# A rank-32 correction folded into the feed-forward weight of an eight-core attention block

### Which function is being tuned?

```python
out = _local_attn(split(x @ Wq + bq), split(x @ Wk + bk), split(x @ Wv + bv))
x = _layernorm(x + out @ Wo + bo)
base = jnp.einsum('bsd,od->bso', x, W) + b                    # W: 1024 x 1024
correction = jnp.einsum('bsr,or->bso', jnp.einsum('bsd,dr->bsr', x, V_r), C)   # r = 32
x = _layernorm(x + base + correction)
```

### What does the change do?

The two stages of the correction leave the loop, and `post_C1` starts its own accumulation. In the setup V_r and C are transposed in fp32 to `vrt` and `cmt` (32 x 1024, kept in the second buffer of x until then). Every 128 x 128 block of the feed-forward weight is transposed by an fp32 matmul with an fp32 identity, and a second fp32 matmul adds the product of V_r and C in the same bank, before ScalarE casts the sum to bf16. The tensors `vr`, `ct` and `xr` go, `identf` comes.

```diff
...
-        for ci in range(NCH):
-            w_toks.append(load_cast(i, vr_h[ci * 128:(ci + 1) * 128, :],
-                                    vr[:, ci, :], "ve" if i % 2 else "ac"))
-            i += 1
+        vrt = x_sb[0:32, 1, 0, :]
+        cmt = x_sb[0:32, 1, 1, :]
+        for src_h, dst, bank, bres in [(vr_h, vrt, p0, R["p0"]),
+                                       (cm_h, cmt, p1, R["p1"])]:
+            for c in range(NCH):
+                buf, res = stg[i % 2]
+                tok = kb.emit("sy", lambda e, s=src_h[c * 128:(c + 1) * 128, :], b=buf:
+                              e.dma_start(out=b[:, 0:32], in_=s), waits=res.wr(),
+                              inc=f"di{i % 2}", n=16)
+                res.did_wr(tok)
+                tok = kb.emit("pe", lambda e, b=buf, pb=bank: e.transpose(
+                    pb[0:32, 0:128], b[:, 0:32], identf[:]),
+                    waits=res.rd() + R["identf"].rd() + bres.wr(), inc="pe")
+                res.did_rd(tok)
+                bres.did_wr(tok)
+                tok = kb.emit("ve", lambda e, c=c, d=dst, pb=bank: e.tensor_copy(
+                    out=d[:, c * 128:(c + 1) * 128], in_=pb[0:32, 0:128]),
+                    waits=bres.rd(), inc="ve")
+                bres.did_rd(tok)
+                i += 1
+        lowrank_tok = tok
         for oc in range(NCH):
             buf, res = stg[i % 2]
             tok = kb.emit("sy", lambda e, s=wf_h[oc * 128:(oc + 1) * 128, :], b=buf:
                           e.dma_start(out=b[:], in_=s), waits=res.wr(),
                           inc=f"di{i % 2}", n=16)
             res.did_wr(tok)
-            tok = kb.emit("ve", lambda e, b=buf: e.tensor_copy(out=xb[:, 0, :], in_=b[:]),
-                          waits=res.rd() + R["xb0"].wr(), inc="ve")
-            res.did_rd(tok)
-            R["xb0"].did_wr(tok)
-            p0bf = p0[:].bitcast(BF16)
-            fns = [
-                (lambda e, ci=ci, pb=p0bf: e.transpose(
-                    pb[0:128, ci * 128:(ci + 1) * 128],
-                    xb[:, 0, ci * 128:(ci + 1) * 128], ident[:]))
-                for ci in range(NCH)]
-            tok = kb.group("pe", fns,
-                           waits=R["xb0"].rd() + R["ident"].rd() + R["p0"].wr(),
-                           inc="pe")
-            R["xb0"].did_rd(tok)
-            R["p0"].did_wr(tok)
-            tok = kb.emit("ac", lambda e, oc=oc, pb=p0bf: e.activation(
-                wt[:, :, oc * 128:(oc + 1) * 128],
-                pb[0:128, 0:1024].rearrange("p (c f) -> p c f", c=NCH), AF.Copy),
-                waits=R["p0"].rd(), inc="ac")
-            R["p0"].did_rd(tok)
-            w_toks.append(tok)
-            i += 1
-        for oc in range(NCH):
-            buf, res = stg[i % 2]
-            tok = kb.emit("sy", lambda e, s=cm_h[oc * 128:(oc + 1) * 128, :], b=buf:
-                          e.dma_start(out=b[:, 0:32], in_=s), waits=res.wr(),
-                          inc=f"di{i % 2}", n=16)
-            res.did_wr(tok)
-            tok = kb.emit("ve", lambda e, b=buf: e.tensor_copy(
-                out=xb[:, 0, 0:32], in_=b[:, 0:32]),
-                waits=res.rd() + R["xb0"].wr(), inc="ve")
-            res.did_rd(tok)
-            R["xb0"].did_wr(tok)
-            p1bf = p1[:].bitcast(BF16)
-            tok = kb.emit("pe", lambda e, pb=p1bf: e.transpose(
-                pb[0:32, 0:128], xb[:, 0, 0:32], ident[:]),
-                waits=R["xb0"].rd() + R["ident"].rd() + R["p1"].wr(), inc="pe")
-            R["xb0"].did_rd(tok)
-            R["p1"].did_wr(tok)
-            tok = kb.emit("ac", lambda e, oc=oc, pb=p1bf: e.activation(
-                ct[:, oc * 128:(oc + 1) * 128], pb[0:32, 0:128], AF.Copy),
-                waits=R["p1"].rd(), inc="ac")
-            R["p1"].did_rd(tok)
-            w_toks.append(tok)
+            for half in range(2):
+                bank = p0 if half == 0 else p1
+                bres = R["p0"] if half == 0 else R["p1"]
+                fns = []
+                for c4 in range(4):
+                    ci = half * 4 + c4
+                    fns.append(lambda e, ci=ci, c4=c4, b=buf, pb=bank: e.matmul(
+                        pb[:, c4 * 128:(c4 + 1) * 128],
+                        b[:, ci * 128:(ci + 1) * 128], identf[:],
+                        start=True, stop=False))
+                    fns.append(lambda e, ci=ci, c4=c4, pb=bank, oc=oc: e.matmul(
+                        pb[:, c4 * 128:(c4 + 1) * 128],
+                        vrt[:, ci * 128:(ci + 1) * 128],
+                        cmt[:, oc * 128:(oc + 1) * 128],
+                        start=False, stop=True))
+                tok = kb.group("pe", fns, waits=res.rd() + R["identf"].rd()
+                               + bres.wr() + [lowrank_tok], inc="pe")
+                res.did_rd(tok)
+                bres.did_wr(tok)
+                tok = kb.emit("ac", lambda e, oc=oc, pb=bank, h=half: e.activation(
+                    wt[:, h * 4:(h + 1) * 4, oc * 128:(oc + 1) * 128],
+                    pb[:].rearrange("p (c f) -> p c f", c=4), AF.Copy),
+                    waits=bres.rd(), inc="ac")
+                bres.did_rd(tok)
+                w_toks.append(tok)
             i += 1
...
         load_x(0)
+        R["x1"].did_rd(("pe", kb.cnt["pe"]))
...
-        def post_XR(gi):
-            pw = gi % 2
-            bi = 0
-            x2fm_r = R[f"x2fm_{pw}"]
-            s0res = R[f"s{bi}"]
-            fns = [(lambda e, ci=ci, pw=pw, bi=bi: e.matmul(
-                ps[bi][0:32, 128:256], vr[:, ci, :], x2fm[:, pw, ci, :],
-                start=(ci == 0), stop=(ci == NCH - 1))) for ci in range(NCH)]
-            tok = kb.group("pe", fns, waits=x2fm_r.rd() + s0res.wr(), inc="pe")
-            x2fm_r.did_rd(tok)
-            s0res.did_wr(tok)
-            tok = kb.emit("ve", lambda e, bi=bi: e.tensor_copy(
-                out=xr[:], in_=ps[bi][0:32, 128:256]),
-                waits=s0res.rd() + R["xr"].wr(), inc="ve")
-            s0res.did_rd(tok)
-            R["xr"].did_wr(tok)
...
-        def post_CORR(gi):
-            for half in range(2):
-                bank = p0 if half == 0 else p1
-                bres = R["p0"] if half == 0 else R["p1"]
-                tok = kb.emit("pe", lambda e, b=bank, h=half: e.matmul(
-                    b[:], xr[:], ct[:, h * 512:(h + 1) * 512],
-                    start=True, stop=False),
-                    waits=R["xr"].rd() + bres.wr(), inc="pe")
-                R["xr"].did_rd(tok)
-                bres.did_wr(tok)
...
                     b[:], x2fm[:, pw, ci, :], wt[:, ci, h * 512:(h + 1) * 512],
-                    start=False, stop=(ci == NCH - 1))) for ci in range(NCH)]
+                    start=(ci == 0), stop=(ci == NCH - 1))) for ci in range(NCH)]
...
-            if gi - 2 >= 0 and PHASE >= 4:
-                post_XR(gi - 2)
             if gi - 1 >= 0 and gi - 1 < NW and PHASE >= 4:
                 post_A2(gi - 1)
...
-            if gi - 2 >= 0 and PHASE >= 4:
-                post_CORR(gi - 2)
...
```

More of the change, by code:

```diff
@@ L136, in build_program @@
     wt = S("wt", [128, NCH, D], BF16)
-    vr = S("vr", [128, NCH, 32], BF16)
-    ct = S("ct", [32, D], BF16)
     bqc = S("bqc", [128, NCH], F32)
@@ L147, in build_program @@
     ident = S("ident", [128, 128], BF16)
+    identf = S("identf", [128, 128], F32)
     m01 = S("m01", [128, 128], BF16)
@@ L169, in build_program @@
     x2fm = S("x2fm", [128, 2, NCH, W], BF16)
-    xr = S("xr", [32, 128], BF16)
     outb = S("outb", [128, D], F32)
@@ L196, in build_program @@
           "vprev", "ao", "aofm", "r16", "y1", "y2",
-          "x2_0", "x2_1", "x2b_0", "x2b_1", "x2fm_0", "x2fm_1", "xr",
+          "x2_0", "x2_1", "x2b_0", "x2b_1", "x2fm_0", "x2fm_1",
           "u0", "u1", "p0", "p1", "stgA", "stgB", "stgC",
-          "cols1", "cols2", "ident", "m01", "ones"]}
+          "cols1", "cols2", "ident", "identf", "m01", "ones"]}
     for i in range(4):
@@ L214, in build_program @@
         R["ident"].did_wr(t)
+        t = kb.emit("gp", lambda e: e.memset(identf[:], 0.0), inc="gp")
+        t = kb.emit("gp", lambda e: e.affine_select(
+            out=identf[:], in_=identf[:], compare_op=ALU.not_equal, fill=1.0,
+            base=0, pattern=[[-1, 128]], channel_multiplier=1),
+            waits=[t], inc="gp")
+        R["identf"].did_wr(t)
         t = kb.emit("gp", lambda e: e.memset(m01[:], 0.0), inc="gp")
```

### What does the profiler show before the change?

One profiled execution on the slowest core, in us unless ns is written; L12 is line 12 of the kernel. 1 busy time (PEld: TensorE's weight loads), 2 busy tenths in 40 slices (PEclk: granted clock), 3 DMA queues, 4 the chain that ended last, 5 costly groups with the idle time before them and its releaser, 6 DMA issues.

```text
span 2374.2 us, 37168 instructions; the slowest of 8 cores (2352.8 to 2374.2 us)
## 1 busy us (share of the span) xinstructions
PE 1763.9 (74%) x12733; PEld 907.2 (38%) x12924; DVE 803.8 (34%) x1902; ACT 855.2 (36%) x1381; POOL 419.6 (18%) x297
## 2 busy tenths in 40 slices
PE   0117696878879697887879787887969787887965
PEld 0003344444444343444434343444434443444432
DVE  1112333434333333424333433434333343423332
ACT  2200414244342524334242424335252424334253
POOL 0010112112121212111031212211131211211111
PEclk9978788888979797888979788897879888887977
DMA  6521111102011111101111110101111110201000
GB/s 190 166 50 42 28 45 31 60 16 66 19 36 45 43 48 29 62 14 38 40 45 45 35 56 27 64 11 35 45 46 45 32 58 17 74 11 36 10 19 36
DMA packets 111294, 107.60 MB, mean 45 GB/s; under 512 B 89602, under 2 KB 89602, under 8 KB 111108
## 3 DMA queue, kind: packets, MB, share of 16 engines
q1 hardware_dynamic: 101892, 71.66, 10.6%
q0 software_dynamic: 9216, 33.56, 3.6%
HBM read 54.81 MB, written 33.55 MB: 37 GB/s over the span
## 4 chain that ended last, share of the span: by engine, by line
PE 62%; ACT 15%; DVE 9%; issue 6%; DMA 5%; SPq 2%; ACTq 1%; DVEq 0%; POOL 0%; POOLq 0%
PE p L394 12%; PE p L488 11%; PE p L649 10%; PE ps L649 10%; ACT ep L733 8%; PE ps L671 5%; PE p L671 5%; DVE y L454 4%; ACT aofm L544 3%; PE u L813 3%; PE ps L426 2%; ACT outb L581 2%; PE u L769 2%; DVE y L514 2%; SPq L605 2%
## 5 line engine op out<-in xcount | busy, mean ns | idle before, releaser
L712 PE MATMUL ps<-qfm,kfm 64*128 64x128 bf16 x1792 | 177.3, 253 | 222.2 <-ACT ep L733 218.8
L544 ACT ACTIVATE aofm<-y 128x1024 bf16<-128x1024 f32 x128 | 135.3, 1057 | 569.7 <-DVE y L454 412.7
L526 POOL DMA_DIRECT2D out<-outb x64 | 36.7, 573 | 1663.1 <-DVE x2fm L414 1610.9
L733 ACT ACTIVATE ep<-ps 128x512 bf16<-128x512 f32 x496 | 296.1, 597 | 83.3 <-PE ps L712 8.4
L488 PE MATMUL p<-wt,x2fm 128*128 128x512 bf16 x961 | 302.4, 484 | 8.8 <-issue 6.8
L394 PE MATMUL p<-wo,aofm 128*128 128x512 bf16 x960 | 287.3, 465 | 18.4 <-issue 18.3
L681 ACT CAST v_sb<-p 128x512 bf16<-128x512 f32 x64 | 37.5, 585 | 556.1 <-PE p L671 556.1
L712 PEld LDWEIGHTS ps<-qfm,kfm 64*128 64x128 bf16 x1792 | 109.2, 107 | 271.1 <-issue 266.3
L488 PEld LDWEIGHTS p<-wt,x2fm 128*128 128x128 bf16 x1024 | 119.0, 121 | 174.4 <-issue 120.1
L432 DVE CAST xr<-ps 32x128 bf16<-32x128 f32 x64 | 17.8, 279 | 494.4 <-PE ps L426 494.4
L394 PEld LDWEIGHTS p<-wo,aofm 128*128 128x128 bf16 x1024 | 113.9, 117 | 175.9 <-issue 114.4
(11 more groups left out here) (90 smaller groups left out, 2085.9 us busy)
## 6 DMA issues: line engine op xcount, KB each, us to landing
x_sb<-x SPq DMA_DIRECT2D x16, 2048.0 KB, 9.3
out<-outb POOLq DMA_DIRECT2D x64, 512.0 KB, 3.1
xfm<-xb SPq DMA_TRANSPOSE x512, 2.3
y<-Wq SPq DMA_DIRECT2D x8, 512.0 KB, 4.5
y<-Wk SPq DMA_DIRECT2D x8, 512.0 KB, 4.1
y<-Wv SPq DMA_DIRECT2D x8, 512.0 KB, 4.1
y<-Wo SPq DMA_DIRECT2D x8, 512.0 KB, 4.2
y<-Wf SPq DMA_DIRECT2D x8, 512.0 KB, 4.3
```

What stands on the lines that cost most here:

```text
L544: tok = kb.emit("ac", lambda e: e.activation(aofm[:].rearrange("p c f -> p (c f)"), ybuf[:], AF.Square, accum_out=cols[:, C_VAR:C_VAR + 1] ...
L712: e.matmul(b[:, r:r + 128], ks, qs, start=True, stop=True))
L733: tok = kb.emit("ac", lambda e, b=bank, g=g: e.activation(ep[:, g, :], b[:], AF.Exp, scale=0.125), waits=bres.rd() + eres.wr(), inc="ac")
```

### How fast was the old version?

| | |
|---|---|
| time, median of 3 | 2363.27 us (2362.22 to 2363.33) |
| profiled execution | span 2374.2 us, the slowest of 8 cores (2352.8 to 2374.2) |
| TensorE matmul busy | 1763.9 us, 74% |
| TensorE weight load busy | 907.2 us, 38% |
| VectorE busy | 803.8 us, 34% |
| ScalarE busy | 855.2 us, 36% |
| GpSimd busy | 419.6 us, 18% |
| correction, second stage (L475) | 128 matmuls, 51.2 us; idle before them 112.2 us |
| feed-forward matmuls (L488) | 302.4 us; idle before them 8.8 us |
| start of the first projection (L649) | 193.01 us |

### Faster or slower?

Run time went down by 2.9%.

The changed kernel takes 2293.35 us (median of 3, 2292.35 to 2294.45) against 2363.27 us. The ratio is 0.9705, with a 95% interval from 0.9686 to 0.9724: 70 us faster.

What follows compares the result with a forecast made beforehand. The prediction took TensorE's queue order, with its waits for VectorE and ScalarE, to matter more than its 74% busy share. 2363 - 129 (loop) + 20 (setup) = 2254 us, leaned down to 2248, range 2205 to 2300.

Steps and rivals of the forecast that it cites:

- That the loop gains, and how much: All 64 windows of the loop: 91 us from 48 windows plus 38 us from 16, 129 us less.
- The second stage blocks the attention-value matmuls: Correction matmuls wait for VectorE to empty both banks; without them the attention-value matmuls start about 1.9 us earlier.
- What that is worth: Window end, soon set by VectorE: the last addition starts near 1223.5 instead of 1225.44, 1.9 us in 48 windows.
- The first stage: Rank-32 product before the output projection: starting that 0.95 us earlier gains only about 0.4 us, because of the half clock.
- The two kinds of window: Gain of 1.9 us in 48 windows, and 2.35 us in the 16 leading into projections, where TensorE goes on directly.
- The setup: Fp32 fold of the feed-forward weight: 5 to 7 us a block, about 15 us more; with transposes 20, tail to 60.
- The fp32 transposes: In the setup, transposing V_r and C in fp32: 5 us more.
- what the prediction leaned below its sum: Forecast of 2248 us against a sum of 2254, since a shorter gap may keep TensorE's clock up.
- The way to the other side: Loop hands TensorE time back to ScalarE's exponentials and normalizations, only setup is added: about 2385 us; slower had chance 0.04.

### Why was the prediction right, and which terms were off?

The main cause of the measured 70 us is that two small stages of the correction stood in TensorE's queue on the path that sets the length of a window. With both left out of the loop and the old setup kept, the kernel took 127.0 us less; putting the fp32 fold into the setup took 54.5 of them back. Of the loop's gain, 64.9 us came with the second small stage alone, and 63.6 of these with that stage only moved behind the attention-value matmuls: it had to wait for VectorE to empty two banks, and made those matmuls wait too. So this half is a matter of the order in the queue. The other half is the first small stage's own time on TensorE: 56.4 us came with that stage alone.

- **That the loop gains, and how much.** The prediction summed 129 us for the loop; the traces show 127.5, and the kernel without both stages 127.0. That agreement is luck: the share of the second stage was 38 us too high and that of the first 30 too low.
- **The second stage blocks the attention-value matmuls: right.** They were to start 1.9 us earlier. They started 2.33 us after VectorE's reciprocal on average, and start 0.43 us after it in every trace without the stage in its old place. VectorE's ao scaling (the multiplication by the reciprocals) was to set the end of a window then, and does: the addition behind it waits for VectorE's own queue, and TensorE waits 94.3 us for the ao scaling.
- **What that is worth: too high.** The prediction left about 103 us to the second stage (129 less 64 x 0.4); alone it gave 64.9. The missing part is the clock: with the stage only moved, the last addition came 1.44 us earlier after the reciprocal, but a matmul of the output projection took 513 ns instead of 470, 0.7 us for the sixteen of a window, and the stretch up to the next reciprocal took 0.53 us more.
- **The first stage: too low.** It was given 0.4 us a window, 26 us, since the output projection would stay at half clock for as much longer. In windows without projections this step was right: with the first stage alone left out, the stretch from the output projection to the next reciprocal took 6.29 us instead of 5.27, against the 1.0 us of the stage. What the prediction had at nothing was the rest: the feed-forward matmuls behind it ran faster (441 instead of 497 ns), which brought the last addition 0.45 us forward, and in the windows with projections the output projection was hardly slower (5.34 instead of 5.26 us), so that these became 1.62 us shorter. Besides, the stage had 19.3 us of waits beside its 64.8 us of matmuls, for the scores' bank and for x2fm. Alone it gave 56.4 us.
- **The two kinds of window.** The prediction had 1.9 us for the 48 windows without projections and 2.35 for the 16 with them. From one reciprocal to the next on core 0, the 48 intervals without projections last 23.63 and 22.05 us on average, the 15 with projections 62.34 and 59.10: 1.58 and 3.23 us, 76 + 48 = 124 us together; the other 3 us lie ahead of the first and behind the last reciprocal. In the intervals with projections, these start 7.40 us after the reciprocal instead of 9.44, once VectorE's ao scaling is done, and from there to the next reciprocal another 1.2 us are saved.
- **The setup: the term that was mis-sized most.** The mechanism was right: the fold's matmuls exceed the cadence of the loads, and six blocks delay the load of x. But the prediction had no row for an fp32 matmul, and estimated 5 to 7 us a block and 20 us in all. A block takes 11.6 us (sixteen matmuls, 0.72 us each); six blocks at 11.6 instead of 2.8 us make 53 us. TensorE is busy for 92.59 of the 92.60 us from 113.4 to 206.0 us, and the first projection starts 55.9 us later. The fp32 transposes, put at 5 us, cost about 2. The predicted 2248 us was too low by 45, of which the setup is 36. Another 6 us are what the prediction leaned below its sum for a clock that would stay up; the output projection's stayed down longer instead. The rest is the loop's 1.5 us and about 2 us between profile and timed runs.
- **The way to the other side** (the loop hands its time back, about 2385 us) did not come: TensorE's scores waited 218.8 us for ScalarE's exponentials before and 247.1 us after, so about 28 us went back there, and the loop kept its 127.

The Trainium skill, "FP8 and Floating Point Precision", in its TensorE Precision Notes, gives four passes to a true fp32 matmul. As an estimate from that, four times the 0.126 us of a bf16 transpose here is 0.5 us; the trace has 0.72. The rest may lie in the weight loads: the Trainium skill, "TensorE: Matmul & The Clock Gate", in "Weight-path perf modes", says that the fast weight load is off for fp32, and here the fp32 loads take about 0.25 us each (32.0 us for 128) against 0.10 for bf16 ones (6.2 us for 64). No run here separates the two.

### What carries over to other kernels?

A small matmul that waits for a bank to be emptied delays all that stands behind it in TensorE's queue; what it costs is that wait, so first try another place in the queue, since moving the stage behind the matmuls that were ready gave 63.6 us here and leaving it out 64.9. A one-time setup is not free because it is outside the loop: it has to be priced with its own type and shape, and followed to the load that stands behind it on the queue: 11.6 us a block instead of 2.8 held up the load of x here, and took 54.5 of the loop's 127.0 us back. When TensorE's clock moves between its two levels, price a gain by the stage that is waited for: when the first stage left, the output projection lost 51 ns a matmul and the feed-forward gained 56.

### What did the runs show of the hardware?

- An fp32 matmul of 128 columns takes 0.72 us at a granted clock of 1.00, 5.7 times the 0.126 us of a bf16 transpose of that size (1.01 us for eight, also at 1.00), and 32 rows of depth cost the same 0.72 us as 128. So the rank-32 product took half of the fold's TensorE time.
- Starting TensorE's dense work earlier does not end its half clock equally earlier. In the changed kernel the output projection's sixteen matmuls took 5.2 us in one window and 6.3 us in the one before it, after nearly the same idle time ahead of the scores (4.83 and 4.76 us); on average 465 ns a matmul became 523 there, while 484 became 383 in the feed-forward. With the first stage alone left out, the stretch from the output projection to the reciprocal grew from 5.27 to 6.29 us in windows without projections, and only from 5.26 to 5.34 us in those with them. What sets the moment at which the clock rises stays open here.
- Replacing 512 DMA transposes by plain copies left the loop's time alone (2166.4 and 2169.7 us), and only the first projection came 20.2 us earlier.
